# GpSimd's work of an expert tile in another order: sends, next fetches, and the split of first-layer weights one tile earlier

### Which function is being tuned?

```python
top_idx = jnp.argmax(gate_logits, axis=-1)
for e in range(NUM_EXPERTS):
    mask = (top_idx == e)[..., None].astype(x.dtype)
    h = jax.nn.relu(jnp.einsum('bsd,df->bsf', x, w1[e]) + b1[e])     # 256 -> 1024
    y = jnp.einsum('bsf,fd->bsd', h, w2[e]) + b2[e]                  # 1024 -> 256
    out = out + mask * y
...
x = x + gb * _L0_ffn_ref(h, ...)
```

### What does the change do?

GpSimd's loop is written in another order. Two fetches and the split of tile 1 stand before the loop; inside, the send of the last tile comes first, then the fetch of the next tile, then the split of the tile two on. No helper changes, and no other engine's code.

```diff
+            fetch(0)
+            fetch(1)
+            split(1)
             for k in range(NT):
-                fetch(k)
                 if there(k - 1):
                     send(k - 1)
-                if there(k + 1):
-                    split(k + 1)
+                    if there(k + 1):
+                        fetch(k + 1)
+                if there(k + 2):
+                    split(k + 2)
             send(NT - 1)
```

### What did one profiled run look like?

One profiled execution on the slowest core, in us unless ns is written; L12 is line 12 of the kernel. 1 busy time (PEld: TensorE's weight loads), 2 busy tenths in 40 slices (PEclk: granted clock), 3 DMA queues, 4 the chain that ended last, 5 costly groups with the idle time before them and its releaser, 6 DMA issues. The chain is left out here.

```text
span 2065.1 us, 38705 instructions
## 1 busy us (share of the span) xinstructions
PE 1860.0 (90%) x15410; PEld 952.3 (46%) x15410; DVE 1758.6 (85%) x1822; ACT 1377.4 (67%) x2504; POOL 676.0 (33%) x456
## 2 busy tenths in 40 slices
PE   7977999999999999999999999999996587777785
PEld 4532333333333333333333333333346477777775
DVE  6778799999999999999999999999554488888785
ACT  1321788888888888888888888888852144444442
POOL 1125111341261161152141233127203345555553
PEclk9975799999999999999999999999996589888888
DMA  5763111511421321241151151112544366555540
GB/s 190 220 160 91 38 49 43 105 63 47 75 76 63 68 63 66 66 83 44 66 106 44 44 107 64 44 45 76 189 119 156 109 195 186 179 187 182 162 152 23
DMA packets 143428, 208.84 MB, mean 101 GB/s; under 512 B 42954, under 2 KB 88557, under 8 KB 141456
## 3 DMA queue, kind: packets, MB, share of 16 engines
q1 hardware_dynamic: 130992, 179.18, 30.3%
q0 software_dynamic: 7904, 18.80, 3.2%
q10 hardware_dynamic: 4352, 8.39, 1.2%
HBM read 123.15 MB, written 73.45 MB: 95 GB/s over the span
## 5 line engine op out<-in xcount | busy, mean ns | idle before, releaser
L1244 DVE TENSOR_REDUCE att_mx<-att_PM 128x2 f32<-128x1024 f32 x1024 | 1245.4, 1225 | 77.9 <-PE att_PM L1101 71.2
L1212 ACT ACTIVATE att_probs<-att_PS 128x512 f32<-128x512 f32 x2048 | 1113.2, 597 | 197.3 <-PE att_PS L1088 159.7
L1134 PE MATMUL att_PV<-att_probs,att_VU 128*32 128x256 f32 x8192 | 659.2, 394 | 7.8 <-ACT keep_sums L1233 6.2
L1088 PE MATMUL att_PS<-att_QE,K 50*128 50x512 f32 x2048 | 537.2, 500 | 2.0 <-ACT att_probs L1212 1.8
L1101 PE MATMUL att_PM<-K,QM 50*128 50x512 f32 x2048 | 441.0, 415 | 21.9 <-DVE att_mx L1244 14.9
L1088 PEld LDWEIGHTS att_PS<-att_QE,K 50*128 50x128 f32 x2048 | 204.1, 185 | 436.8 <-ACT att_probs L1212 413.7
L1134 PEld LDWEIGHTS att_PV<-att_probs,att_VU 128*32 128x32 f32 x8192 | 163.0, 108 | 371.0 <-issue 205.4
L978 POOL CAST att_mh<-att_m 128x16 fp32r<-128x16 f32 x32 | 6.3, 198 | 814.2 <-DVE att_m L1251 814.2
L1101 PEld LDWEIGHTS att_PM<-K,QM 50*128 50x128 f32 x2048 | 207.5, 192 | 44.4 <-DVE att_mx L1244 36.5
L1842 ACT ACTIVATE KS<-ffn_psh,ffn_b 128x256 f32<-128x256 f32 x184 | 77.2, 473 | 215.4 <-issue 191.8
L1891 DVE CAST ffn_hid_hi<-KS 128x512 fp32r<-128x512 f32 x92 | 146.2, 1589 | 16.6 <-ACT KS L1842 12.0
(11 more groups left out here) (211 smaller groups left out, 1789.2 us busy)
## 6 DMA issues: line engine op xcount, KB each, us to landing
H<-in_w SPq DMA_DIRECT2D x44, 1024.0 KB, 6.7
routed_rows<-att_filling SPq DMA_DIRECT2D x32, 1088.0 KB, 4.3
att_QE<-QM SPq DMA_DIRECT2D x32, 512.0 KB, 3.0
QS<-qkT SPq DMA_DIRECT2D x186, 64.0 KB, 2.4
KS<-qkT SPq DMA_DIRECT2D x42, 256.0 KB, 9.2
qkT<-KS ACTq DMA_DIRECT2D x16, 512.0 KB, 5.0
all_X<-routed_rows SPq DMA_DIRECT2D x23, 258.0 KB
all_X<-in_x SPq DMA_DIRECT2D x4, 1024.0 KB, 9.8
```

The costliest lines, as they stand in the source:

```text
L1088: nc.tensor.matmul(PS[score_bank(i)][:], K[r % BODY // CHUNKS][rows, ab, kt * P:(kt + 1) * P], QE[r % 2][rows, ab, :], start=True, stop=Tr ...
L1134: last = nc.tensor.matmul(PV[32 * h:32 * h + VW, cols], VU[r // CHUNKS % 2][:, j, h, :], probs[:, j % SLOTS, h, cols], start=j == 0 and ha ...
L1212: nc.scalar.activation(probs[:, kt % SLOTS, h, :], PS[score_bank(i)][:], ACT.Exp).then_inc(exps, 1)
L1244: nc.vector.reduce_max(mx[:, r % 2, at:at + 2, kc], PM[bank][:], AX).then_inc(maxima, 1)
```

### How long did it take before?

| | us |
|---|---|
| median of 3 runs | 2062.97 (2055.48 to 2063.46) |
| the profiled execution | 2067.15 |
| its span, first to last instruction | 2065.1 |
| mean granted TensorE clock over the span | 0.928 of full speed |

### Did it help?

Change in run time: -5.0%.

| | before | changed |
|---|---|---|
| median of four runs each, us | 2063.05 | 1958.95 (1950.58 to 1960.23) |
| ratio to before | | 0.9495, 95% interval 0.9461 to 0.9529 |
| profiled execution; its span, us | 2067.15; 2065.1 | 1960.23; 1958.2 |
| first y to last y in the trace, us | 386.6 | 278.9 |

The change makes the kernel 104 us faster, 5.05%. Forecast were 1985 us, 78 us less than before: the sign, the stage and the mechanism came as forecast, the tile came out shorter. The time lies outside the forecast's own band of 1968 to 1999 us, and inside the range only because that was widened to take in rivals 1 and 2. In the changed kernel the lines behind GpSimd's loop stand four lower: L1891 is L1895, L1893 is L1897, L1861 is L1865, and the three finishing operations are L1875, L1879 and L1881 (before: 1871, 1875, 1877).

A forecast was written before the change was run, and what follows sets the result against it. VectorE standing still while GpSimd's split runs was taken as the bound. First y 1668.6, second 1683.4, 19 tiles at 14.2, then 10.7 and 11.25: last y 1975.2, execution 1989.5, median 1985 us; range 1948 to 2025.

The forecast's parts named there:

- What held the kernel: Experts' stage: VectorE's cast L1891 or subtraction L1893 stands still while GpSimd's split runs; a split costs 6.6 us per tile.
- Which lines a split holds: On VectorE, L1875 and L1877, two SBUF operands each, wait behind the split; L1871, one operand in PSUM, runs beside it.
- Rival 1: Held less: VectorE's finishing operations run beside the split; 12.4 us per tile, 1951 us; chance 0.10.
- The size of a tile: From y to y, split from 7.7 to 12.45 plus 1.45 gives 13.9 us; 14.2 taken as middle with 14.6.
- the sign that I had named: VectorE's L1875 at 3 to 4 us in some 21 of 23 tiles.
- the other way, 14.6: The split gets in between the halves of VectorE's L1861, and L1871 is behind it too; 14.6 us per tile.
- The start: First y at 1668.6 against 1666.3, 2.3 us lost; second y about 1683.4 against 1685.1, its split from 1676.1.
- TensorE's clock: At layer 2, TensorE waits about 1 us for the first pair and 0.4 before each other, instead of 4.2 at once.
- Rivals 2 and 4: TensorE's clock. 2: low for two stretches of layer 2, 2008 us, chance 0.11; 4: low throughout, about 2139 us, 0.05.
- rival 3: The collision stays: w1's high part comes late, the next tile's pairs are held; 17.4 to 17.8 per tile; chance 0.06.
- The rule that spoke against the change: GpSimd's descriptors wait during VectorE's two-port casts: 1.7 us at most, a tile 14.5 us, 6 us more in all.
- The first-layer weights are ready a tile early: Splitting for the tile two on readies layer 1's weights early, which was never waited for; worth 0 us.

The follow-up runs named there:

- short_split_old_order: The kernel before, but from tile 2 on each half of a split covers 16 of 1024 columns; 1934.44 us.
- split_not_ahead: The changed kernel with the split of tile k+1 in place of tile k+2 behind the fetches, and none ahead of the loop; 2020.1 us.
- split_before_fetch: The changed kernel with the split of tile k+2 ahead of the fetch of tile k+1: sends, split, fetches; 1966.77 us.
- split_four_pieces: The changed kernel with each half of the split cut in two, so four GpSimd instructions of 128x512; 1976.56 us.
- casts_on_scalar: The changed kernel with the four casts of a tile's hidden blocks on ScalarE behind its relus, in place of VectorE; 1942.31 us.

### Why was the prediction right, and where it was off?

- **What held the kernel.** Right: short_split_old_order takes nearly all of the split away in the old order and the stage falls from 386.6 to 258.1 us.
- **Which lines a split holds.** Right, and now shown: L1879 and L1881, two SBUF operands each, are held; L1875, one operand in PSUM, is not, with a maximum of 0.692 us in 23 tiles that mostly lie beside a split. That is what the Trainium skill says ("SBUF — State Buffer", "Who interferes with whom"), with an exception that the prediction left out, for VectorE's two-port modes, which casts can enter. The rows of before could not show L1875; they do show that one SBUF operand alone is no safety, since the casts L1891 have one and were held. Rival 1 had the opposite and falls, although its time of 1951 us was nearer: its tile of 12.4 was right in size for a wrong reason.
- **The size of a tile: the step that was mis-sized.** "The split ... waits and runs from 7.7 to 12.45", L1875 and L1877 "come behind it, 1.45: y to y is 13.9 us", then 14.2 as the middle with 14.6. Measured: the split starts 7.0 behind y, takes 5.31, and y follows 0.54 behind it: 12.86. The start is earlier since the first cast starts 0.08 before y's row ends and not 0.15 behind it, four pairs take 4.37 and not 4.6, and the split's row starts 0.23 before L1865 ends. Behind the split I counted two whole operations where 0.54 remained, since L1879 got in between the halves; so the sign that I had named, this operation at 3 to 4 us, did not come either. And the other way, 14.6, never came in the steady tiles; averaging it in cost 0.3. 19 tiles x 1.34 = 25 of the 29 us by which the last y was too late.
- **The start.** The second y was forecast at 1683.4 and came at 1679.95; the split there began at 1674.1, not 1676.1. Of the 2 us by which the first y should come later nothing can be said: it moves by 10 us between executions.
- **TensorE's clock.** I allowed for pauses in each tile; they were 0.2 us, and the clock was 1.00 throughout the window. Rivals 2 and 4 fall, and rival 3 with the casts, none of which is near 5 us. With pauses of up to 4.4 us, in split_not_ahead, the clock was 0.91. Two slips in the working move nothing: 30 of 48 matmuls at 5.9 us are 3.7 us, not 3.5, and the kernel before does have stretches at 0.50 longer than 6 us (1674.7 to 1681.5).
- **The rule that spoke against the change** priced sends and fetches beside casts at up to 1.7 us. From y to the split's start it took 7.0 us where the rows of before gave 6.6. Beside the casts the sends took 1.15 and 1.05, against 0.98 with VectorE idle. So the price of the Trainium skill's rule ("SBUF — State Buffer", "The 'DVE blocks DMA' trap (SWDGE)") is at most 0.3 us a tile here, and not 1.7. What did cost is the second fetch: 1.99 us beside L1865, a subtraction with two SBUF operands and no cast, against 1.04 for the first (and 1.52 before).
- **What was overlooked.** "The first-layer weights are ready a tile early, which was never waited for: 0 us". True of the kernel before, and the wrong question: the split can stand behind the fetches without holding up layer 1 only because it is a tile ahead. Without that, split_not_ahead, layer 1 waits 44 us for it, the split meets longer work again, and two thirds of the gain are lost; with that alone, split_before_fetch keeps 93 of 108 us, since the wait for the high part already puts the split behind the pairs.

### What carries over to other kernels?

When a VectorE instruction has a maximum many times its median, look at what GpSimd does beside it before looking at its inputs. In this kernel VectorE's casts and its instructions with two SBUF operands took turns with GpSimd's subtractions, and the instruction with one operand in PSUM did not. So look for a place where VectorE has such work or none; here, doing the split a tile ahead is what made the later place affordable. Check which other instruction the moved work will meet: the second weights' low part was the costliest one to hold in split_four_pieces. Where two ways are worked out for a collision, forecast one and keep the other for the range.

### What did the runs show that I had not expected?

Whether VectorE gets in between two GpSimd instructions that follow each other is not given. In the kernel before, the cast stood through both halves (5.61 us); after the change, L1879 asked 2.1 us into the split and got in between; in casts_on_scalar, L1884 asked 1.1 us into it and stood through both (4.26 us). In split_four_pieces L1882 and L1884 got in between pieces, and L1868, in the next tile, stood through all four. What decides this no run here tells.
